# Pairing the exponentials of the last 24 heads, one buffer per group of row maxima, and a new order of work

**Profile.** The page is one execution under the profiler, slowest core; times in us unless marked ns, Lnnn a source line. Parts: engine busy times, 40 slices in busy tenths (PEclk is TensorE's granted clock), DMA queues, the critical chain, the costliest instruction groups (busy, mean ns, idle before and its releaser), DMA issues.

```text
span 87.0 us, 2883 instructions; the slowest of 8 cores (84.3 to 87.0 us)
## 1 busy us (share of the span) xinstructions
PE 79.7 (92%) x1193; PEld 54.1 (62%) x1193; DVE 67.0 (77%) x138; ACT 57.9 (67%) x119; POOL 24.6 (28%) x56
## 2 busy tenths in 40 slices
PE   5999999999999899969989998999999999999910
PEld 1255554223446567637776676887789898988800
DVE  0032599999999999998999959745389877769970
ACT  0620039596799768988899689759998557897000
POOL 7994005950000000000000000033119483424670
PEclk9999999999999999999999999999999999999995
DMA  0878900282000000000000000000000000000013
GB/s 2 287 117 81 159 8 0 24 123 27 2 0 2 8 0 2 8 6 0 9 0 2 11 0 2 8 0 2 8 0 8 0 0 0 0 8 0 0 39 86
DMA packets 3280, 2.25 MB, mean 26 GB/s; under 512 B 1404, under 2 KB 2732, under 8 KB 3268
## 3 DMA queue, kind: packets, MB, share of 16 engines
q0 software_dynamic: 848, 0.75, 7.4%
q1 hardware_dynamic: 2096, 0.94, 4.2%
q10 hardware_dynamic: 324, 0.38, 1.5%
HBM read 2.53 MB, written 0.26 MB: 32 GB/s over the span
## 4 chain that ended last, share of the span: by engine, by line
PE 56%; DVE 29%; ACT 3%; issue 3%; DMA 3%; POOL 2%; POOLq 1%; SPq 1%
DVE negmax L908 22%; PE rear_ps L583 13%; PE rear_ps L593 5%; PE exp_ps L568 4%; PE max_ps L705 4%; PE max_ps L543 3%; DMA q_op<-negrow 3%; ACT probs L779 3%; PE rear_ps L568 2%; PE max_ps L605 2%; PE max_ps L649 2%; PE max_ps L646 1%; POOL rstd L1044 1%; PE exp_ps L661 1%; PE max_ps L661 1%
## 5 line engine op out<-in xcount | busy, mean ns | idle before, releaser
L908 DVE TENSOR_REDUCE negmax<-max_ps 128x2 f32<-128x1024 f32 x32 | 37.0, 1218 | 0.4 <-PE max_ps L543 0.3
L779 ACT ACTIVATE probs<-exp_ps 128x512 f32<-128x512 f32 x46 | 25.8, 599 | 1.8 <-PE exp_ps L568 1.5
L583 PE MATMUL rear_ps<-probs,v_op 128*32 128x128 f32 x512 | 16.7, 275 | 0.1
L543 PE MATMUL max_ps<-k_op,q_op 48*128 48x512 bf16 x64 | 15.7, 384 | 1.0 <-DVE negmax L908 0.9
L568 PE MATMUL exp_ps<-q_op,k_op 50*128 50x128 bf16 x184 | 14.4, 217 | 0.1
L583 PEld LDWEIGHTS rear_ps<-probs,v_op 128*32 128x32 f32 x512 | 13.2, 109 | 1.9 <-issue 1.0
L1041 POOL TENSOR_SCALAR veps<-mv 128x1 f32<-128x1 f32 x8 | 1.5, 190 | 42.2 <-DVE mv L927 42.0
L779 ACT ACTIVATE probs<-rear_ps 128x512 f32<-128x512 f32 x18 | 10.8, 602 | 3.3 <-PE rear_ps L568 2.2
L568 PEld LDWEIGHTS exp_ps<-q_op,k_op 50*128 50x128 bf16 x184 | 9.8, 94 | 3.2 <-ACT probs L779 1.2
L543 PEld LDWEIGHTS max_ps<-k_op,q_op 48*128 48x128 bf16 x64 | 4.4, 93 | 6.2 <-issue 3.5
L568 PE MATMUL rear_ps<-q_op,k_op 50*128 50x128 bf16 x72 | 7.0, 217 | 0.5 <-DMA q_op<-negrow 0.5
(11 more groups left out here) (176 smaller groups left out, 148.9 us busy)
## 6 DMA issues: line engine op xcount, KB each, us to landing
xt<-in_x_t SPq DMA_DIRECT2D x1, 256.0 KB, 3.6
wqkv_sb<-in_w_qkv ACTq DMA_DIRECT2D x1, 256.0 KB, 3.7
upm<-in_up_main POOLq DMA_DIRECT2D x1, 256.0 KB, 6.8
dnm<-in_down_main POOLq DMA_DIRECT2D x1, 256.0 KB, 4.2
q_op<-negrow SPq DMA_DIRECT2D x16, 2.0 KB
out_y<-y_out SPq DMA_DIRECT2D x4, 64.0 KB, 1.6
shup_sb<-in_sh_up SPq DMA_DIRECT2D x1, 128.0 KB, 4.2
upt<-in_up_tail POOLq DMA_DIRECT2D x1, 128.0 KB, 6.0
```

The source lines that it names most:

```text
L543: mm(banks[name], q_op[rows, pair, P * c:P * (c + 1)], k_op[rows, pair, :], start=True, stop=True)\
L583: m = mm(pv_ps[VCOLS * j:VCOLS * (j + 1), P * a:P * (a + 1)], v_op[:, t, UNIT_HEADS * a + QUAD * parity + j, :], probs[:, q % PROB_RING, j ...
L779: nc.scalar.activation(probs[:, q % PROB_RING, e % QUAD, :], banks[EXP_BANK[e]], ACT.Exp, scale=SCALE)\
L908: nc.vector.tensor_reduce(negmax[:, u % 2, :, 0, pp], max_ps[:, 2 * (n % 2):2 * (n % 2) + 2, :], AX.X, ALU.max, negate=True).then_inc(max_ ...
```

**Old kernel.**

- median of 3 runs (lowest, highest): 89.86 us (88.46, 96.18)
- profiled execution: time, span of its slowest core: 88.76 us, 87.0 us
- PE / DVE / ACT / POOL busy: 79.7 / 67.0 / 57.9 / 24.6 us
- chain that ended last: PE 56%, DVE 29%, ACT 3%, DMA 3%
- DVE row maximum over two banks: 32 x 1218 ns
- ACT exponential of one head, 128x512: 64 x about 600 ns
- ACT placing of two banks of keys, 128x1024: 3 x 1114 ns
- idle time of DVE just before the row maxima, in all: 0.4 us

**Reference program.**

```python
attn = jnp.einsum('bhsd,bhtd->bhst', q, k) / scale      # scale = HEAD_DIM ** (-0.5)
attn = jax.nn.softmax(attn, axis=-1)
out = jnp.einsum('bhst,bhtd->bhsd', attn, v)
...
x = _layernorm(x + _L0_attn_ref(x, Wq, Wk, Wv, Wo), axis=-1)
x = _layernorm(x + _L0_ffn_ref(x, gate_w, expert_bias, w_up, w_down, shared_w_up, shared_w_down), axis=-1)
```

**Modification.** Heads are numbered 0 to 63 in order of work. From head 40 (`PAIRED_FROM`) on, the two heads of a pair are made together: their products alternate between the two halves of the rows, go into two neighbouring banks, and one ACT instruction over 1024 columns takes both exponentials. Each of the 8 groups of row maxima has its own negmax and negrow, so the waits that guarded the two buffers are gone; the copy of the last group's rows goes from ACT to DVE. All slot tables, the homes of the products in PSUM and the banks of the exponentials are new; END_SLOT goes from 241 to 232. Some small operations change engine: among the first ones, DVE now places the first key bank and does one rotary addition and leaves the third part of the keys to POOL; later some routing steps go from DVE to POOL, some copies between ACT and DVE. Three short fills without use of their result (`FILL_SLOT`) are added, two of them at the end. Paths for a group by product, and for a norm on ACT, are in the code, but the tables don't use them.

```diff
-EXP_SLOT = (43, 45, 47, 51, ... 182, 186, 187, 188, 194, 195, 196)
+EXP_SLOT = (45, 47, 49, 54, ... 140, 142, 144, NEVER, 148, NEVER, 151, ... 178, NEVER, 181, NEVER)
 DVE_PLACE_SLOT = (
-    NEVER, 8, NEVER, NEVER)
+    6, NEVER, 9, NEVER)
 DVE_SPLIT_SLOT = (
-    NEVER, NEVER, NEVER, 6, 7, NEVER, NEVER, NEVER, 9)
+    NEVER, NEVER, NEVER, NEVER, 8, 10, NEVER, NEVER, 7)
+PAIRED_FROM = 40
...
+            def exp_scores_of_two(e):
+
+                _, c, a, i = unit_of(e, UNIT_HEADS)
+                pair = UNIT_PAIRS * a + i // 2
+                g = GROUP_OF[e // 2]
+                if e // 2 == NEG_GROUPS[g][FIRST_PAIR]:
+                    pe.wait_ge(neg_placed[g], 32)
+                first = EXP_BANK[e]
+                wait_two(first)
+                for t in range(CHUNKS):
+                    for w in range(2):
+                        rows = slice(HALF * w, HALF * w + EXP_ROWS)
+                        m = mm(two_banks[first][:, w, P * t:P * (t + 1)], k_op[rows, pair, P * t:P * (t + 1)],
+                               q_op[rows, pair, P * c:P * (c + 1)], start=True, stop=True)
+                        if t == CHUNKS - 1:
+                            m.then_inc(exp_filled, 1)
+                two_read_by(first, probs_ready, e + 2)
...
+            def probabilities_of_two(e):
+
+                act.wait_ge(exp_filled, e + 2)
+                q = e // QUAD
+                if e % QUAD == 0:
+                    act.wait_ge(pv_done, q - PROB_RING + 1)
+                nc.scalar.activation(probs[:, q % PROB_RING, e % QUAD:e % QUAD + 2, :], two_banks[EXP_BANK[e]], ACT.Exp,
+                                     scale=SCALE).then_inc(probs_ready, 2)
...
             def row_max(n):
-                if pp == 0 and u >= 2:
-                    dve.wait_ge(neg_filled, u - 1)
...
-            def take_negmax_rows(u):
-                act.wait_ge(neg_filled, u + 1)
-                if u >= 2:
-                    act.wait_ge(neg_placed[u % 2], 32 * (u // 2))
...
+            def take_negmax_rows(g):
+
+                act.wait_ge(neg_filled, g + 1)
```

More of the change, by code:

```diff
@@ L88 @@
 DVE_SLOT = (
[L89 to L96, removed]
+    (48, 49, 54, 56, 58, NEVER, 64, 65, 67, 68, 74, 76, NEVER, NEVER, 51, NEVER, NEVER, 75, NEVER, 80, NEVER, 71,
+     89, 94, 103, 115, 124, 60),
@@ L97 @@
+    (55, 57, 66, 69, 72, 83, 85, NEVER, 95, 97, 100, NEVER, 102, NEVER, 62, NEVER, NEVER, NEVER, NEVER, 86, 99,
+     NEVER, 107, 105, 116, 120, 127, NEVER),
+    (63, 70, 77, 78, 79, 87, 88, 91, 93, 96, 104, 106, 110, 61, 73, NEVER, NEVER, NEVER, NEVER, NEVER, 111, 101,
+     112, 118, 122, 123, 128, 81),
+    (82, 84, 90, 92, 98, 108, 109, NEVER, 113, 114, 117, NEVER, NEVER, NEVER, NEVER, NEVER, NEVER, NEVER, NEVER,
+     NEVER, NEVER, NEVER, 119, 121, 125, 126, 129, NEVER))
 POOL_SLOT = (
-    (15, 16, 24, 19, 21, NEVER, 22, 32),
@@ L120 @@
 VALUES_SLOT = (
-    62, 75, 81, 89, 108, 117, 126, 140, 146, 155, 166, 167, 183, 198, 199, 200)
+    59, 71, 80, 106, 114, 124, 134, 143, 149, 159, 163, 166, 176, 177, 186, 187)
 PE_NEG_SLOT = (
-    31, 49, 74, 90, 109, 127, 147, 168)
+    32, 53, 72, 84, 115, 125, 150, 164)
 ACT_NEG_SLOT = (
-    9, 16, 26, 34, 44, 52, 62, 71)
+    8, 15, 24, 29, 44, 49, 61, NEVER)
+DVE_NEG_SLOT = (
+    NEVER, NEVER, NEVER, NEVER, NEVER, NEVER, NEVER, 59)
+NEG_GROUPS = (
+    (0, 4, False), (4, 4, False), (8, 4, False), (12, 4, False), (16, 4, False), (20, 4, False), (24, 4, False),
+    (28, 4, False))
@@ L127, with neg_rows @@
+FIRST_PAIR, N_PAIRS, BY_PRODUCT = range(3)
+GROUP_OF = tuple(g for g, group in enumerate(NEG_GROUPS) for _ in range(group[N_PAIRS]))
+PRODUCT_ROWS = 36
+def neg_rows(g):
+    return PRODUCT_ROWS if NEG_GROUPS[g][BY_PRODUCT] else 4 * NEG_GROUPS[g][N_PAIRS]
 (H_REST0, H_REST1, H_QA, H_QB, H_K00, H_K01, H_K02, H_K1, H_K2, H_K3, H_Q0, H_Q1, H_Q2, H_Q3) = range(14)
 PE_PLACE_SLOT = (
-    6, 5, 8, 11, 7, 9, 10, 12, 20, 23, 35, 26, 30, 38)
+    8, 5, 6, 10, 7, 9, 11, 16, 12, 25, 40, 31, 36, 28)
 (C_QA, C_QB, C_K0, C_K1, C_K2, C_K3, C_K4, C_Q0, C_Q1, C_Q2, C_Q3, C_V) = range(12)
@@ L204, in build_layer @@
         v_op = sb("v_op", [P, CHUNKS, HEADS, VCOLS])
-        negmax = sb("negmax", [P, 2, 2, NEG_PARTS, UNIT_PAIRS])
-        negrow = sb("negrow", [NEG_PARTS * UNIT_HEADS, 2, P], BF16)
+        negmax_all = [sb(f"negmax{g}", [P, neg_rows(g)]) for g in range(len(NEG_GROUPS))]
+        negmax = [a[:, 0:4 * group[N_PAIRS]].rearrange("p (w n j) -> p w n j", w=2, n=NEG_PARTS)
+                  for a, group in zip(negmax_all, NEG_GROUPS)]
+        negrow = [sb(f"negrow{g}", [P, P], BF16) for g in range(len(NEG_GROUPS))]
+        neg_select = {pairs: sb(f"neg_select{pairs}", [P, 2, pairs, P], BF16) for pairs in neg_selects}
         probs = sb("probs", [P, PROB_RING, QUAD, CHUNKS * P])
@@ L228, in build_layer @@
         rstd = sb("rstd", [P, 2, CHUNKS])
+        shift = sb("shift", [P, 2, CHUNKS])
         x1 = sb("x1", [P, CHUNKS, DIM])
@@ L299, in build_layer @@
         neg_filled = sem("neg_filled")
-        neg_taken = sem("neg_taken")
-        neg_placed = [sem("neg_placed0"), sem("neg_placed1")]
+        neg_taken = [sem("neg_taken_act"), sem("neg_taken_dve")]
+        neg_placed = {g: sem(f"neg_placed{g}") for g, group in enumerate(NEG_GROUPS) if not group[BY_PRODUCT]}
+        neg_select_loaded = sem("neg_select_loaded")
+        negmax_cleared = sem("negmax_cleared")
         exp_filled = sem("exp_filled")
@@ L304, in build_layer @@
         pv_done = sem("pv_done")
-        u_taken = [sem(f"u_taken{c}") for c in range(CHUNKS)]
+        u_taken = [sem("u_taken_act"), sem("u_taken_dve")]
         ut_filled = sem("ut_filled")
@@ L310, in build_layer @@
         ot_filled = sem("ot_filled")
-        ot_taken = [sem(f"ot_taken{c}") for c in range(CHUNKS)]
+        ot_taken = [sem("ot_taken_act"), sem("ot_taken_dve")]
         y_filled = [sem("y1_filled"), sem("y2_filled")]
@@ L353, in build_layer, with neg_seen, norm_seen, taken_seen @@
                    "dn1": (0, 512), "y2": (0, 128)}
-        home = ({"ut": "mx2", "ot": "mx1", "y": "mx0", "x1t": "misc", "gate": "mx3", "sh": "mx3",
[7 rows of a table removed]
-        k_home = ("pv", "ex0", "pv", "ex0")
-        rest_home = ("pv", "pv", "ex0", "ex0")
-        proj_home = ("mx0", "mx1")
+        home = ({"ut": "misc", "ot": "mx0", "y": "misc", "x1t": "mx2", "gate": "mx3", "sh": "mx3",
[7 rows of a table added]
+        k_home = ("pv", "pv", "ex0", "ex0")
+        rest_home = ("ex0", "ex0", "pv", "pv")
+        proj_home = ("mx0", "mx1")
+        def neg_seen(g):
+            on_dve = DVE_NEG_SLOT[g] != NEVER
+            return neg_taken[on_dve], sum((DVE_NEG_SLOT[i] != NEVER) == on_dve for i in range(g + 1))
+        def norm_seen(which, c):
+            slots = [ACT_SLOT[i][(A_X1, A_OUT)[which]] for i in range(c + 1)]
+            on_dve = slots[c] == NEVER
+            return norm_done[on_dve][which], sum((s == NEVER) == on_dve for s in slots)
+        def taken_seen(taken, k, c):
+            on_dve = ACT_SLOT[c][k] == NEVER
+            return taken[on_dve], sum((ACT_SLOT[i][k] == NEVER) == on_dve for i in range(c + 1))
+        def x1t_seen(c):
+            on_dve = DVE_SLOT[c][D_X1T] != NEVER
+            return x1t_taken[on_dve], sum((DVE_SLOT[i][D_X1T] != NEVER) == on_dve for i in range(c + 1))
         def bank(c, use):
@@ L386, in _, with place_negmax @@
         def _(sp):
-            def place_negmax(u):
-                _, c, a, _ = unit_of(u, 1)
-                sp.wait_ge(neg_taken, u + 1)
+            def place_negmax(g):
+                first, pairs, _ = NEG_GROUPS[g]
+                c, pair = divmod(first, PAIRS)
+                sp.wait_ge(*neg_seen(g))
                 for w in range(2):
                     row = HALF * w + SCORE_ROWS
-                    sp.dma_start(q_op[row:row + NEG_PARTS, UNIT_PAIRS * a:UNIT_PAIRS * (a + 1), P * c:P * (c + 1)],
-                                 negrow[UNIT_HEADS * w:UNIT_HEADS * (w + 1), u % 2, :]).then_inc(neg_placed[u % 2], 16)
+                    sp.dma_start(q_op[row:row + NEG_PARTS, pair:pair + pairs, P * c:P * (c + 1)],
+                                 negrow[g][2 * pairs * w:2 * pairs * (w + 1), :]).then_inc(neg_placed[g], 16)
             sp.dma_start(xt[:, :], x_t).then_inc(xt_loaded, 16)
@@ L399, in _ @@
             sp.dma_start(eid[:, :], consts[:, P:P + EXPERTS]).then_inc(tables_loaded, 16)
+            for pairs, src in neg_selects.items():
+                for w in range(2):
+                    dst = neg_select[pairs][HALF * w:HALF * w + PRODUCT_ROWS].rearrange("p w j s -> p (w j s)")
+                    sp.dma_start(dst.bitcast(F32), src).then_inc(neg_select_loaded, 16)
             for dst, src in post_weights:
                 sp.dma_start(dst, src).then_inc(post_w_loaded, 16)
-            for u in range(UNITS):
-                place_negmax(u)
+            for g, group in enumerate(NEG_GROUPS):
+                if not group[BY_PRODUCT]:
+                    place_negmax(g)
```

(122 more changed lines are left out.)

87 lines of the change are left out of this document (48 added, 39 removed), and 44 rows, old and new, of tables (EXP_BANK, EXP_SLOT, MAX_SLOT, PE_SLOT).

**Outcome.** Run time went up by 2.4%.

| | before | after |
|---|---|---|
| time, median (lowest, highest) of 5 runs each | 88.99 us (88.46, 96.18) | 91.93 us (90.49, 95.19) |
| profiled execution: time, span of the slowest core | 88.76 us, 87.0 us | 90.49 us, 88.6 us |
| PE / DVE / ACT / POOL busy | 79.7 / 67.0 / 57.9 / 24.6 us | 82.6 / 66.4 / 57.0 / 24.2 us |
| ACT exponential of two heads, 128x1024 | none | 12 x about 1024 ns |
| idle time of DVE just before the row maxima, in all | 0.4 us | 2.4 us |

The kernel became slower: the ratio is 1.0235, with a 95% interval from 1.0182 to 1.0289, which leaves open whether it is over 2%. The ratio rests on two executions of the kernel after, 90.49 and 91.38 us; those in which a die ran longer at a lower clock, or which took over 1.5% more than the fastest of their kernel, as the 91.93 us of the median did, are left out of it.

The account below looks back on a forecast made before the run. VectorE's row maxima were taken to bound the kernel until about 54 us, then TensorE to about 81 us. From the profiled 88.76 us: minus 1.3 (pairs), minus 0.5 (gap), plus 0.5 (later start) = 87.5 us, between 85.7 and 89.6 us.

Parts of the forecast that it names:

- The row maxima set the pace up to 54 us, TensorE from there: Whole kernel: VectorE's row maxima bound it until about 54 us, then TensorE, busy without a gap, to about 81 us.
- Seven pairs gain 0.19 us each, 1.3 us: Score products of the last 24 heads on TensorE: about five of 12 pairs already overlap, seven gain, 1.3 us in all.
- The gap of TensorE between 35 and 40 us halves, 0.5 us: TensorE around the negative maxima: its 0.96 us gap may shrink by half with the new order, 0.5 us gained.
- The first row maximum starts 0.5 us later: VectorE's start: drops one 0.69 us step, takes on a key bank and an addition, some 1.2 us; 0.5 us later.
- Buffers of their own are worth nothing; ACT's gain is off the path: VectorE waited only 0.4 us before its row maxima; ScalarE's paired exponentials gain 1.0 us but ScalarE isn't the limit.
- The rival, 0.3 us of waiting for two banks in each pair, 92 us: TensorE waits 0.3 us in each of 12 pairs; with the later start about 92 us; slower by over 2% given 0.14.

**Why the prediction was wrong.**

The prediction was 87.5 us, 2.6% faster; the kernel measured 91.93 us in the median and is 2.35% slower. The 2.6% set a sum that starts from one execution of 88.76 us against a median of 89.86 us; on its own base the forecast gain was 1.3 us, 1.4%.

**The main cause of the outcome is TensorE's granted clock.** In the new order it falls from 1.00 to 0.50, that is from 2.4 to 1.2 GHz, for 3.4 to 6.8 us between 34.8 and 44 us, in both profiled executions on several cores. The slowest core of the profiled execution had a span of 88.64 us where the slowest of before had 86.96, and 1.53 of these 1.69 us are its row maxima (VectorE's 32 reductions over the scores), 41.65 against 40.12 us, which waited for products at half clock. In both executions that the ratio rests on, the slowest core was one with a low mean clock (88.6 us at 0.974, 89.6 at 0.954), while no core that kept its clock took more than 87.7 us; before, the slowest was at 87.0. Of the mean loss of 2.1 us (89.1 - 87.0), an estimate from these spans gives about 0.7 to the change at full clock and about 1.4 to the fall. Run a second time on another chip, the slowest core fell for 6.8 us and its row maxima took 42.30 us, 2.18 of the 2.8 us that it was longer than the slowest of before.

Two experiments show the cause. With two products of 128 rows added to the changed kernel, a core whose full clock had come at the same moment as that of a fallen one kept it and ended at 87.8 in place of 89.7 us; as a whole that kernel wasn't faster (92.78 us), because another core fell earlier, from 18.7 to 32.3 us. And the kernel before, with a single product of no use taken out at 38.2 us and nothing else, fell on three cores, whose row maxima took 41.55 to 41.73 us where the others took 39.9 to 40.1, and became 1.0% slower.

What TensorE did before it fell: on the slowest core it was busy for 5.28 of the 5.90 us between two blocks of values products (probabilities times v; 33.7 to 39.6 us), with score products of 48 or 50 rows and one product of 128 rows whose result isn't used (a fill). A core that kept its clock shows the same 5.27 of 5.90 us. In the kernel before such blocks were 4.1 us apart there, and TensorE was busy for less, 4.94 of the same 5.90 us, at full clock. So the busy share of the profile doesn't tell a core that falls from one that doesn't. The Trainium skill, "TensorE: Matmul & The Clock Gate", Part 1: The HAM clock gate, says that "the default state is throttled, and activity releases the throttle". The rows agree with it as far as they go: with one product less three cores had stretches at 0.50, and with five more all eight cores kept a mean of 0.999 or more in the profiled execution.

The steps of the prediction:

- *The row maxima set the pace up to 54 us, TensorE from there.* Right for a core at full clock: 40.10 us in both kernels for DVE's stretch, and TensorE without a gap behind it. Wrong in that it took the clock for given. The prediction had no term for it, though the order of nearly every slot was new; on the four fallen cores of the profiled execution the fall cost 1.5 to 2.5 us of row maxima (41.65 to 42.57 us in place of 40.1).
- *Seven pairs gain 0.19 us each, 1.3 us.* This term of the sum failed too: it was about 0.5 us. The 1.3 us came from 0.42 us for two single heads and 0.23 us for two issued together, but 0.23 us is the time of one of the eight products. In the rows below, eight hold the chain for 0.34 us before and for 0.33 after, and the 0.21 us are what a third head adds behind two. Also, by the slot table of before seven of the 12 pairs already stood next to each other, and not five. Counted from the end of one product to the end of the next, a score product behind the last row maximum took 46 ns before and 38 after (55 recorded in 2.54 us, 64 in 2.45). That gain comes from heads that stand together: with the products of a pair not alternated but one head after the other, TensorE's list took 27.96 against 27.94 us.
- *The gap of TensorE between 35 and 40 us halves, 0.5 us.* The gap did shrink, from 0.96 to 0.34 us, and gave nothing: DVE was busy for 5.00 of 5.00 us there in both kernels. By the prediction's own first sentence TensorE was not the limit in that stretch; a term was counted on an engine that didn't set the pace.
- *The first row maximum starts 0.5 us later.* Right: 15.35 against 14.82 us on two cores whose full clock came at about the same moment (9.4 and 9.5 us), 0.53 us. The 1.2 us put down for what DVE takes on came from no row; the two steps measured 0.73 and 0.54 us. With the first key bank and one addition taken off DVE again it started 0.26 us earlier, and that was lost before the third row maximum.
- *Buffers of their own are worth nothing; ACT's gain is off the path.* Right: the stretch is as long as before where the clock held, and the one instruction of 1.02 us in place of two of 0.60 (12 x 0.18 = 2.1 us less) shows in no end time.
- *The rival, 0.3 us of waiting for two banks in each pair, 92 us.* The time came near it by luck, for another reason: with separate waits TensorE's list was as long.
- Not foreseen: TensorE's list after the last row maximum isn't shorter but 0.2 us longer (27.99 against 27.77). 28 more values products are left for it (220 in 6.47 us, 192 in 5.65 before), which the gain of the pairs and about 0.6 us less of other products don't make up for.

The rows on the price of a pair, from the chain that ended last (start us, us, what), before:

```profile
65.09 0.34 PE exp_ps L568 x8
65.44 0.21 PE rear_ps L568 x4
```

and after, where a pair with other work ahead of it takes 0.33 us and one right behind another pair 0.22:

```profile
62.98 0.33 PE exp_ps L659 x8
63.31 0.22 PE max_ps L659 x8
```

The Trainium skill, "TensorEngine Tiling (Array Packing)", Key Properties, says that different tiles can execute weight loads and products in parallel. The trace agrees: eight products of both halves behind another pair took 0.22 us, as long as the four of one half behind a pair (0.21).

Without the fall the sum is 0.5 + 0.2 - 0.1 = 0.6 to 0.7 us slower, as the cores that kept their clock show (87.33 against 86.65 us). Why the new order loses the clock on one core and not on the next stays open. Keeping the clock by added products didn't bring the time back either: five of them held it on all eight cores of the profiled execution, at 0.6 us of row maxima, and the kernel took 91.41 us; 0.7 us of that lie outside of every core's span (2.5 us beyond the slowest span, where the profiled executions of before and after have 1.8) and aren't explained.

**What to carry to other kernels.**

When an order of work is changed, look at what TensorE does in each stretch where another engine sets the pace: a full clock there is a condition of the plan, and a product that "does nothing" may be what holds it. Read the span and the clock of every core, for the slowest decides, and compare cores whose full clock came at the same moment. Before a rearrangement is credited with a gain, look whether neighbouring instructions in the old order already overlap, and price them together and not one alone.

**What was not expected of the hardware.**

- Taking out one product at 38.2 us made the kernel before 1.0% slower: in the profiled execution three cores ran at half clock for 3.4 us.
- A fall needn't come in a stretch that looks idle: 5.28 of 5.90 us busy ahead of it. In one run a core fell from 18.7 to 32.3 us and lost about 4.6 us of row maxima (44.89 against 40.25 us), while the seven others, with the same program, stayed at 1.00 there.
- The moment of the first full clock, by the trace's record, differs by core, from 3.7 to 12.1 us, and moves the whole of a core: of the kernel before, with the same work, cores ended between 84.3 and 87.0 us. In the kernel after, four input products took 1.88 us on core 3, whose clock had come, and 3.02 us on core 6, whose clock had not; their first row maxima began at 13.0 and 15.2 us.
